# Keys and values copied out together, squares moved to VectorE, prologue and last group reordered, decay, gate and sum kept in PSUM

**Profiler page.** The page is one execution under the profiler, slowest core; times in us unless marked ns, Lnnn a source line. Parts: engine busy times, 40 slices in busy tenths (PEclk is TensorE's granted clock), DMA queues, the critical chain, the costliest instruction groups (busy, mean ns, idle before and its releaser), DMA issues.

```text
span 718.7 us, 11172 instructions
## 1 busy us (share of the span) xinstructions
PE 657.5 (91%) x3710; PEld 522.9 (73%) x3710; DVE 438.5 (61%) x793; ACT 403.9 (56%) x997; POOL 406.6 (57%) x392
## 2 busy tenths in 40 slices
PE   6659799999999999999999999999986999899987
PEld 6658688687687878777787877778544998677753
DVE  4344564755656475565647565565684699778822
ACT  3436466646564664656466566646761586677530
POOL 0404238827673782767287376825855369688520
PEclk9878899999999999999999999999996999999989
DMA  9301002010210201021020101100190684366000
GB/s 316 122 7 59 30 1 89 10 50 9 80 60 1 88 8 54 4 85 60 1 88 2 60 1 58 60 1 1 73 424 30 228 316 185 138 258 250 0 0 16
DMA packets 13977, 59.73 MB, mean 83 GB/s; under 512 B 2096, under 2 KB 6576, under 8 KB 8032
## 3 DMA queue, kind: packets, MB, share of 16 engines
q1 hardware_dynamic: 13920, 59.01, 22.2%
HBM read 58.75 MB, written 0.26 MB: 82 GB/s over the span
## 4 chain that ended last, share of the span: by engine, by line
PE 60%; DVE 18%; issue 8%; ACT 7%; POOL 4%; DMA 1%; SPq 0%; DVEq 0%; ACTq 0%; POOLq 0%
PE bank L1178 13%; PE bank L1180 12%; PE bank L1179 12%; PE bank L1279 10%; DVE cacc L1097 4%; PE bank L1356 2%; PE bank L1398 2%; DVE dec L1135 2%; PE bank L1238 2%; DVE pe_in L949 2%; DVE q_tmp L903 1%; DVE seg_hi L1109 1%; POOL xn L550 1%; PE bank L1292 1%; PE bank L1461 1%
## 5 line engine op out<-in xcount | busy, mean ns | idle before, releaser
L1178 PE MATMUL bank<-wkv_hi,kv_hi 128*128 128x256 f32 x544 | 159.1, 292 | 6.2 <-ACT v L657 3.6
L686 ACT ACTIVATE pe_in<-bank,k_rs 128x512 f32<-128x512 f32 x136 | 93.9, 691 | 122.6 <-DVE top L933 100.3
L550 POOL TENSOR_TENSOR xn<-xn,pe_in 128x512 f32<-128x512 f32 x113 | 146.8, 1299 | 27.6 <-ACT pe_in L692 23.3
L1180 PE MATMUL bank<-wkv_hi,kv_lo 128*128 128x256 f32 x544 | 155.3, 286 | 0.0
L1179 PE MATMUL bank<-wkv_lo,kv_hi 128*128 128x256 f32 x544 | 155.0, 285 | 0.0
L1279 PE MATMUL bank<-pe_in,v 128*128 128x512 f32 x272 | 136.8, 593 | 0.2 <-ACT pe_in L692 0.2
L933 DVE SCALAR_TENSOR_TENSOR top<-bank,k_rs,top 128x512 f32<-128x512 f32 x128 | 95.6, 747 | 41.7 <-PE bank L1180 41.5
L1178 PEld LDWEIGHTS bank<-wkv_hi,kv_hi 128*128 128x128 f32 x544 | 105.0, 193 | 11.3 <-ACT v L657 4.6
L1179 PEld LDWEIGHTS bank<-wkv_lo,kv_hi 128*128 128x128 f32 x544 | 104.9, 193 | 4.0
L1178 PE MATMUL bank<-qt_hi,kt_hi 128*128 128x512 f32 x136 | 99.0, 728 | 9.2 <-DVE res_odd L972 5.0
L1180 PEld LDWEIGHTS bank<-wkv_hi,kv_lo 128*128 128x128 f32 x544 | 104.8, 193 | 0.0
(11 more groups left out here) (173 smaller groups left out, 1255.5 us busy)
## 6 DMA issues: line engine op xcount, KB each, us to landing
w_in<-in_w_xbc SPq DMA_DIRECT2D x12, 1024.0 KB, 7.3
wx_raw<-in_wq SPq DMA_DIRECT2D x8, 1024.0 KB, 4.8
wx_raw<-in_wo SPq DMA_DIRECT2D x8, 1024.0 KB, 4.8
w_in<-in_w_gate SPq DMA_DIRECT2D x8, 1024.0 KB, 5.4
w_in<-in_w_out SPq DMA_DIRECT2D x8, 1024.0 KB, 4.8
wkv_raw<-in_wkv SPq DMA_DIRECT2D x8, 512.0 KB, 3.3
pe_in<-in_ctx_t SPq DMA_DIRECT2D x8, 512.0 KB, 8.2
gate<-in_norm_w SPq DMA_DIRECT2D x1, 2048.0 KB, 7.0
```

The lines of the kernel that those rows point to most:

```text
L550: nc.gpsimd.tensor_tensor(xn[:, :], before, pe_in[:, j, :], ALU.add).then_inc(sum_ok, 1)
L686: nc.scalar.activation(pe_in[:, j, :], score_bank(n)[:, :], ACT.Copy, scale=k_rs[g % 2][:, j:j + 1])\
L1178: nc.tensor.matmul(dst, a_hi, b_hi, start=start, stop=False)
L1180: return nc.tensor.matmul(dst, a_lo, b_hi, start=False, stop=stop)
```

**Starting point.**

| | before |
|---|---|
| median of 3 runs | 719.56 us (718.85 to 719.63) |
| profiled execution, its span | 720.47 us, 718.7 us |
| busy: TensorE, VectorE, ScalarE, GpSimd | 657.5, 438.5, 403.9, 406.6 us |
| keys copied by VectorE (L890), x136 | 287 ns each |
| squares by ScalarE (L653), x136 | 274 ns each |
| scores out by ScalarE (L686), x136 | 691 ns each |
| exponential by ScalarE (L692), x136 | 636 ns each |
| running maximum by VectorE (L933), x128 | 747 ns each |
| shift by VectorE (L949), x136 | 678 ns each |
| exponentials summed by GpSimd (L550), x113 | 1299 ns each |
| decay times mask by VectorE, both from SBUF (L1135), x16 | 1705 ns each |
| gate, both from SBUF (L1143), x8 | 958 ns each |
| y plus the skip part, one from PSUM (L1150), x8 | 681 ns each |
| y normed and gated (L1153), x8 | 1257 ns each |
| mean granted clock of TensorE, share of full | 0.962 |

**Task.**

```python
x = x + xattn(layernorm(x), ctx_4096, Wq, Wk, Wv, Wo, q_norm_w, k_norm_w)
x = x + mamba2(layernorm(x), in_proj_w, conv_weight, ...)       # 64 heads in 8 groups
x = x + ffn_with_lora(layernorm(x), ...)

# xattn: x is 128 x 512, the context 2048 x 512; 32 query heads, 8 key and value heads of 128
kv = concatenate([context, latents])                            # 2176 rows
q, k, v = latents @ Wq, kv @ Wk, kv @ Wv                        # by head
q, k = rms_norm(q, q_norm_w), rms_norm(k, k_norm_w)
out = (softmax(q @ k.T / sqrt(128)) @ v) @ Wo

# mamba2, per step of 128: conv of 4 taps, silu; the scan as a masked product of decays
state = state * dA_t + dtx_t * B_t;  y_t = state . C_t;  y = y + x * D
yn = y * rsqrt(mean(y * y over a group) + eps) * norm_weight * silu(gate)
out = yn @ out_proj_w.T
```

**Modification.** One ScalarE operation copies values and keys of a tile out of their bank together, into one tensor with slots for both. VectorE squares the keys from there, after that copy. The bank is awaited, as before, through the values' semaphore.

```diff
-        v = [asb(f"v{n}", [P, TILES, HD]) for n in range(2)]
-        kraw = asb("kraw", [P, KRAW_SLOTS, HD])
+        kvn = asb("kvn", [P, 2 * TILES + KRAW_SLOTS, HD])
             def keys_values_out(n):
...
-                act.wait_ge(kraw_ok, n + 1)
-                if n:
-                    act.wait_ge(k_ms_ok, n)
-                nc.scalar.activation(junk[:, :], kv_bank(n)[:, 0:HD], ACT.Square, scale=HD ** -0.5,
-                                     accum_out=k_ms[g % 2][:, j:j + 1]).then_inc(k_ms_ok, 1)
+                act.wait_ge(kv_done, n + 1)
+                if kraw_batches_before(n):
+                    act.wait_ge(k_tp, kraw_batches_before(n))
+                    act.wait_ge(k_ms_ok, kraw_tile_before(n) + 1)
...
-                nc.scalar.activation(v[g % 2][:, j, :], kv_bank(n)[:, HD:2 * HD], ACT.Copy).then_inc(v_ok, 1)
+                a, b = value_slot(n), key_slot(n)
+                nc.scalar.activation(kvn[:, a:b + 1:b - a, :], kv_bank(n)[:, 0:2 * HD].rearrange("p (k d) -> p k d", k=2), ACT.Copy)\
+                    .then_inc(v_ok, 1)
-            def keys_out(n):
-                dve.wait_ge(kv_done, n + 1)
-                if kraw_batches_before(n):
-                    dve.wait_ge(k_tp, kraw_batches_before(n))
-                nc.vector.tensor_copy(kraw[:, n % TILES % KRAW_SLOTS, :], kv_bank(n)[:, 0:HD]).then_inc(kraw_ok, 1)
+            def key_squares(n):
+                g, j = divmod(n, TILES)
+                key = kvn[:, key_slot(n), :]
+                dve.wait_ge(v_ok, n + 1)
+                if n:
+                    dve.wait_ge(k_ms_ok, n)
+                nc.vector.scalar_tensor_tensor(out=junk[:, :], in0=key, scalar=1.0 / HD, in1=key, op0=ALU.mult, op1=ALU.mult,
+                                               accum_out=k_ms[g % 2][:, j:j + 1]).then_inc(k_ms_ok, 1)
```

```diff
-        FIRST_KV = 12
+        FIRST_KV = 15
-        FIRST_WQ_STEPS = (3, 4, 5, 6)
+        FIRST_WQ_STEPS = (1, 2, 3, 4)
-                if j == 8:
+                if j == 7:
                     queries(0)
+                if j == 12:
+                    queries_transposed(0)
                 keys_values(j)
-            queries_transposed(0)
```

```diff
-POOL_SUMS_LAST = 9
+POOL_SUMS_LAST = 11
-        def wo_bank(h):
-            return bank[h % 2]
+        def wo_bank(g, h):
+            return bank[(0, 1, 3, 4)[h]] if g == GROUPS - 1 else bank[h % 2]
-        WQ_STEPS, WO_STEPS = (1, 2, 3, 4), (8, 9, 10, 11)
+        def wo_quarter_at(g, j):
+
+            if g in (-1, GROUPS - 1):
+                return None
+            if g < GROUPS - 2:
+                return (g, j - 8) if 8 <= j < 12 else None
+            if j < 4:
+                return g, j
+            return (g + 1, j - 6) if 6 <= j < 10 else None
-                if h >= 2:
+                if h >= 2 and g < GROUPS - 1:
                     pe.wait_ge(res_ok, g * HPG + h)
```

```diff
-                        nc.scalar.activation(dec[g % 2][:, 4 * half:4 * half + 4, :].rearrange("p h n -> p (h n)"),
-                                             bank[half][:, :], ACT.Exp).then_inc(dec_ok, 1)
+                        nc.scalar.activation(bank[half][:, :], bank[half][:, :], ACT.Exp).then_inc(dec_ok, 1)
-                        nc.vector.tensor_tensor(dec[g % 2][:, h, :], dec[g % 2][:, h, :],
+                        nc.vector.tensor_tensor(dec[g % 2][:, h, :], bank[half][:, :].rearrange("p (h n) -> p h n", h=4),
-                    nc.vector.tensor_tensor(gate[:, s], gate[:, s], sg[t % 2][:, :], ALU.mult).then_inc(gatew_ok, 1)
+                    nc.vector.tensor_tensor(gate[:, s], gate[:, s], bank[3][:, :], ALU.mult).then_inc(gatew_ok, 1)
+                    nc.vector.tensor_tensor(bank[6][:, :], bank[6][:, :], xd[g % 2][:, :], ALU.add).then_inc(y_ok, 1)
-                    nc.vector.scalar_tensor_tensor(out=y[g % 2][:, :], in0=y[g % 2][:, :], scalar=g_rs[:, g:g + 1],
+                    nc.vector.scalar_tensor_tensor(out=y[g % 2][:, :], in0=bank[6][:, :], scalar=g_rs[:, g:g + 1],
-                            pe.wait_ge(dec_ok, 2 * (g - 1) + half + 1)
+                            pe.wait_ge(mix_ok, 2 * (g - 1) + half + 1)
-                        pe.wait_ge(gate_ok, t)
+                        pe.wait_ge(gatew_ok, t)
-                        pe.wait_ge(y_ok, g)
+                        pe.wait_ge(yn_ok, g)
```

More of the change, by code:

```diff
@@ L153, in perceiver_program @@
         gate = sb("gate", [P, MI])
-        sg = [sb(f"sg{n}", [P, BLK]) for n in range(2)]
         sq = sb("sq", [P, GW])
@@ L317, in kt_slot, with value_slot, key_slot, kraw_tile_before @@
             return kt_slots(j // KT_BATCH).start + j % KT_BATCH
-        def kraw_batches_before(n):
+        def value_slot(n):
+            return n % (2 * TILES)
+        def key_slot(n):
+            return 2 * TILES + n % TILES % KRAW_SLOTS
+        def kraw_tile_before(n):
             g, j = divmod(n, TILES)
             if j >= KRAW_SLOTS:
-                return batch_of(n - KRAW_SLOTS) + 1
+                return n - KRAW_SLOTS
             if g == 0:
-                return 0
-            last = max(t for t in range(TILES) if t % KRAW_SLOTS == j)
-            return batch_of((g - 1) * TILES + last) + 1
+                return -1
+            return (g - 1) * TILES + max(t for t in range(TILES) if t % KRAW_SLOTS == j)
+        def kraw_batches_before(n):
+            before = kraw_tile_before(n)
+            return batch_of(before) + 1 if before >= 0 else 0
         def scores_before_batch(B):
@@ L336, in scores_before_batch @@
             return g * TILES if b == KT_BATCHES - 1 else (g - 1) * TILES + KT_BATCH * (b + 3)
-        FIRST_KV = 12
+        FIRST_KV = 15
         def kv_at(g, j):
-            if g == -1 and j < TILES - FIRST_KV:
-                return [FIRST_KV + j]
+            if g == -1 and j in (1, 4):
+                return [{1: FIRST_KV, 4: FIRST_KV + 1}[j]]
             if 0 <= g < GROUPS - 1 and j <= 8:
@@ L377, in sums_by, with wo_parts @@
             return g * SUMS + min(j, POOL_SUMS_LAST if g == GROUPS - 1 else SUMS)
-        WQ_STEPS, WO_STEPS = (1, 2, 3, 4), (8, 9, 10, 11)
+        WQ_STEPS = (1, 2, 3, 4)
+        def wo_quarter_at(g, j):
[6 more added lines that the diff above has]
+            return (g + 1, j - 6) if 6 <= j < 10 else None
+        def wo_parts(g):
+            return (wq_hi, wq_lo) if g == GROUPS - 1 else (wo_hi, wo_lo)
         def big_buffer(kind, k):
@@ L419, in _ @@
             for n in range(HALVES):
-                sp.dma_start(staged(n), ctx_t[:, :, n * HALF:(n + 1) * HALF]).then_inc(ctx_in[n], 16)
                 if n == 0:
                     sp.dma_start(res[:, :], x).then_inc(x_in, 16)
-                if n == 2:
+                sp.dma_start(staged(n), ctx_t[:, :, n * HALF:(n + 1) * HALF]).then_inc(ctx_in[n], 16)
+                if n == 1:
                     load(wx_raw, wq[0], wx_in)
@@ L552, in _ @@
             layernorm_root(1)
-            for k in range(2):
+            for k in range(4):
                 lo_quarter(wq_hi_ok, 0, k, wq_hi, wq_lo, wq_ok)
             key_roots(0)
-            for k in range(2, 4):
-                lo_quarter(wq_hi_ok, 0, k, wq_hi, wq_lo, wq_ok)
             key_roots(1)
@@ L575, in group @@
                         query_root(g + 2)
-                    if g >= 0 and j in WO_STEPS:
-                        lo_quarter(wo_hi_ok, g, WO_STEPS.index(j), wo_hi, wo_lo, wo_ok)
+                    if wo_quarter_at(g, j):
+                        p, k = wo_quarter_at(g, j)
+                        lo_quarter(wo_hi_ok, p, k, *wo_parts(p), wo_ok)
             for g in range(-1, GROUPS):
@@ L723, in _ @@
                     hi_quarter(0, FIRST_WQ_STEPS.index(j), wq_hi, wq_hi_ok, 0)
-                if j == 9:
+                if j == 7:
                     queries_raw(0)
-            queries_hi(0)
+                if j == 13:
+                    queries_hi(0)
             def group(g):
@@ L744, in group @@
                         queries_raw(g + 2)
-                    if more2 and j == 11:
+                    if more2 and j == 14:
                         queries_hi(g + 2)
[L747 to L750, removed]
+                    if wo_quarter_at(g, j):
+                        p, k = wo_quarter_at(g, j)
+                        if k == 0 and p == GROUPS - 1:
+                            act.wait_ge(q_done, GROUPS)
+                        elif k == 0 and p:
+                            act.wait_ge(wo_done, HPG * p)
+                        hi_quarter(p, k, wo_parts(p)[0], wo_hi_ok, wx_loads_before_wo(p))
                     if g >= 0 and j == TILES - 1:
@@ L812, in gate_silu @@
                 act.wait_ge(blk_done, blocks_to("gate", g))
-                if g >= 2:
-                    act.wait_ge(gatew_ok, g - 1)
-                nc.scalar.activation(sg[g % 2][:, :], bank[3][:, :], ACT.Silu).then_inc(gate_ok, 1)
+                nc.scalar.activation(bank[3][:, :], bank[3][:, :], ACT.Silu).then_inc(gate_ok, 1)
             gate_hi(0)
```

(58 more changed lines are left out.)

1 line of the change is left out of this document (removed).

**Forecast.** Binding: TensorE nearly always busy in repeated groups with two gaps each, query waits in the prologue, GpSimd's Wo split in the last group. Terms 6 + 8 - 6 + 11 + 4 = 23 us gave 697 us, range 688 to 709.

**Effect.** The edit saved 3.6% of the run time.

The changed kernel takes 692.36 us (median of 4 runs, 691.76 to 695.92); before, run beside it, 719.2 us. The ratio is 0.9641, with a 95% interval of 0.9605 to 0.9678: 27 us less. The profiled execution took 692.72 us, its span is 691.0 us.

A forecast was written before the change was run, and what follows sets the result against it.

The forecast's parts named there:

- prologue: Prologue: three more tiles projected behind the query's chain mostly remove TensorE's 4.4 and 2.2 us query waits; about 6 us gained.
- state-space stage: State-space stage: VectorE's operations on two SBUF operands come near 0.7 us; only part of TensorE's y waits returns; 4 us gained.
- the middle of the groups: Middle of six groups: normed queries no longer hold VectorE ahead of keys' low parts; 6 times 1.4 us, about 8 us.
- the last group: Last group: Wo split one group earlier (6.24 us), row sums shared better, four banks spare a projection wait; about 11 us.
- The end of the groups: Group ends: squares wait for ScalarE's copy behind an exponential, projections' additions come 1.1 us later; 6 us lost.
- The feared coupling: Seven groups: VectorE-ScalarE loop with key batches takes 3.5 us beyond TensorE's work; 24.5 us added, near 721 us; slower 0.04.

The follow-up runs named there:

- the last experiment: Changed kernel with the square between groups behind the additions, plus query squares, GpSimd's root and normed queries two steps later: 695.43 us, ratio 0.9675.

**Why the prediction came out right, and where its steps missed.**

The forecast was 697 us (688 to 709), and 692.4 us were measured; of its five terms four were well off, prologue and state-space stage too small, the middle of the groups and the last group too large. The errors partly cancelled, so it is in part luck that the sum came within 5 us; the direction and the reason given for the state-space stage were right.

**The main cause.** Half of the 27 us, more than any other part that was run alone gave, comes from the operands kept in PSUM in the state-space stage: with that part alone the kernel took 705.5 us against 719.2, that is 13.65 us of 26.8. Of the four operations of VectorE that this part touches, three had two operands in SBUF. With one of them in PSUM they ran at 0.67 to 0.75 us in place of 0.96 to 1.7 us, and VectorE was busy 56.4 us in the steps in place of 76.8. TensorE's waits for y fell from 6.9 to 0.9 us, and the steps run at TensorE's own pace, 81.3 us busy of 81.8. The forecast said that these operations would come near 0.7 us, which was right, but that TensorE was almost full and only part of its waits for y would come back: 4 us forecast and 13.6 measured, so this term was mis-sized. It read TensorE's 84.7 us busy of 89.9 and did not ask at which clock: in steps and tail before, the granted clock was 0.96 and 0.91 on average, with three stretches at half speed (1.2 in place of 2.4 GHz), 13.6 us long in all. Each began within 1.3 us of the end of a wait of TensorE, of 1.32, 2.65 and 2.55 us, the last two for y. With the waits the stretches went too, and both stages have a clock of 1.00. For the same matmuls TensorE was busy 113.1 us in steps and tail before and 106.4 us after, 6.7 us less, and idle 13.0 and 6.1 us, 6.9 us less. Together that is the 13.6 us.

**Why these operations were slow.** It is not two operands in SBUF by themselves, but GpSimd at work at the same time. The gate product, with both operands in SBUF, took 676 to 679 ns in the six of eight cases in which no GpSimd instruction overlapped it, and 1776 and 1815 ns in the two in which some did. The normed and gated y, also with both in SBUF, took 750 ns without and 1750 to 1777 ns beside GpSimd. With one operand in PSUM the decay and gate products took 671 to 679 ns beside GpSimd as well. The relief is therefore not a sum of its parts: with the decay alone moved to PSUM, 713.3 us were measured. Its product fell from 1705 to 677 ns, but the gate, untouched, now started while GpSimd was making the low part of the decay's matrix, and rose from 958 to 1953 ns on average. Only when gate and y have an operand in PSUM as well is all of it kept. The Trainium skill says in "SBUF — State Buffer", section "Who interferes with whom", that a VectorE instruction with two SBUF inputs contends with a GpSimd instruction that reads SBUF, and that one with at most one SBUF input, outside VectorE's 2-port modes, doesn't. The records agree: 676 to 679 ns against 1776 and 1815 ns for one and the same gate product, and 671 to 673 ns with an operand in PSUM.

**The prologue: 6 us forecast, 16.8 us in the profile.** The forecast was that three more tiles, projected behind the query's chain, would mostly remove TensorE's two waits for the queries. By stage this is the largest gain, but a good part of it is the joint copy's, which costs as much again in the groups: the kernel with all of the change but the joint copy took 690.3 us. The two waits for the queries did shrink, from 6.6 to 2.3 us. With the reordering alone the kernel took 712.4 us, 6.8 us less, so this part of the forecast was the right size for the order. What it left out is that the joint copy also acts here: without it, all else changed, the prologue is 89.6 us long in place of 79.8. TensorE's waits for ScalarE's copy of the values, 4.7 us there, are 0.8 us in the changed kernel, though those for the context's low parts rose from 2.1 to 4.9 us; the one copy takes 378 ns of ScalarE where square and values took 274 ns each. As the prologue varied by 6 us between two profiles of one and the same program for it, the copy's share is 4 to 10 us. Half of the gain is clock: it was 0.86 before and 0.98 after.

**The middle of the groups: 8 us forecast, about 1 us measured.** The forecast held that VectorE's wait for the root of the query norm kept the keys' low parts back, and that two gaps of TensorE would close when the normed queries came behind them. This step failed. With that move, and without the joint copy, the gaps went from 0.43 and 0.99 us to 0.42 and 0.71 us, and the time of a group from 63.23 to 63.03 us. In the trace, VectorE's copy of tile 15 (in the changed kernel ScalarE's) comes after the query's squares (1.4 us), their sum (0.7 us) and the running maximum, and the next transposes wait for it. With the squares moved back by two steps the gap there went, but the transposes of the queries then waited 1.75 us in each of six groups, and the kernel took 695.4 us in place of 687.2. GpSimd has a hand in this too, which the forecast did not see. The query's squares, with both operands in SBUF, took 1.39 to 1.40 us in all six groups, each time beside a sum of exponentials on GpSimd, and 0.69 us twice in the prologue. The normed queries took 0.69 us in the groups before, and 1.60 us in their new place, beside GpSimd, in the kernel without the joint copy. How much of the gaps this makes was not tested, and what binds the middle stays open.

**The end of the groups: 6 us lost, as forecast.** The square of the tile between two groups now waits for ScalarE's copy, which stands behind an exponential, and the additions of the projections come after it. The next scores waited 1.90 us in place of 0.84, six times, 6.4 us more. With that one square moved behind the additions the wait was 0.63 us and the kernel took 687.2 us, 5.2 us less than the change. The groups lost 9.6 us in all, where 2 us of gain had been forecast: 6.4 us of it at the ends, about 3 us in two groups that took 66 us in place of 64.4, with 3.4 us at the half clock that begin at such an end; the middle gave back 1 us, and some 1.3 us have not been assigned.

**The last group: 11 us forecast, 7.0 us measured.** The forecast took the whole 6.24 us of GpSimd's split of Wo, of which TensorE had waited 5.0 us, and added some 5 us for the row sums and four banks. The wait for Wo is gone, and so is one of 1.16 us that the third projection had for a bank. The rest did not come. The row sums wait 0.6 us for GpSimd's own last sums of exponentials, 1.54 us each, and 3.4 us at the half clock now lie in the weighting of the values, where none lay before. Another 3.4 us at half speed cover most of the projections; before, 13.7 us covered projections and row sums. This part of the change was not run by itself. The parts do add up: with all but the joint copy the kernel is 28.8 us faster than before; reordering (6.8) and state-space part (13.65) leave 8.4 us, and in the profile the last group's stage gives 7.3 us and the repeated groups 1.9 us.

**The feared coupling.** The strongest way to the other side was a loop of VectorE and ScalarE, of maximum, scores out, copy, square and shift, that would take 3.5 us more than TensorE's work in each group. It did not: with the end's square moved, a group takes 63.42 us with the joint copy and 63.03 us without it, 0.4 us more.

**What to carry to other kernels.**

Read a term's clock with its busy time: here some waits of 1.3 to 2.7 us, though not all, were followed by stretches at half speed, and the change that took these waits away gave both back. Look at single records and not only at the mean of a line: one gate product took 0.68 or 1.8 us, and what ran on GpSimd beside it told which. When one of several contending operations is relieved, the contention may pass to the next, so move them together or measure them together. An operation that is handed to another engine takes over that engine's order: look at what stands ahead of its producer there, and place the consumer behind work that others wait for (here one line's place was worth about 5 us).

**What the runs showed of the hardware that was not expected.**

- VectorE's gate product of 128x512 with both inputs in SBUF took 676 to 679 ns with no GpSimd instruction beside it, 1776 and 1815 ns beside products of 128x512 on GpSimd, and 2181 to 2184 ns beside one of 128x1024, behind which it now came once the decay products read a bank.
- TensorE's clock fell to half for 3.4 us in two of six groups of the changed kernel, right after a wait of 1.9 us at the group's end, and in none of the kernels with waits of 0.84 or 0.63 us there. Six waits of 1.75 us in the middle of the groups, in the last experiment, brought no such stretch either.
- A square of 128x128 from SBUF with the row sum took VectorE 277 to 293 ns in the 65 of 136 cases without a GpSimd instruction beside it, no more than a plain copy of the same size from PSUM (287 ns on average). The other 71 took up to 1391 ns, and the mean was 452 ns. So the joint copy brought into the groups what the state-space part took away, a VectorE operation with two SBUF inputs beside GpSimd: the squares' time on VectorE is 61.4 us where the copies' was 39.0 us, while ScalarE's in all went from 403.9 to 380.3 us.
- The same prologue took 79.8 us in one profile and 85.9 us in another.
